# Three gated products of a scan moved from VectorE to GpSimd

**Profile.** How to read it: one execution, slowest core, us unless ns; L and a number is a source line. 1 busy time by engine, 2 the same in 40 slices (tenths; PEclk the granted TensorE clock), 3 DMA queues, 4 the chain that set the end, 5 groups by cost and what they waited for, 6 DMA issues and landing times.

```text
span 193.2 us, 5713 instructions; the slowest of 8 cores (192.6 to 193.2 us)
## 1 busy us (share of the span) xinstructions
PE 182.8 (95%) x1985; PEld 144.7 (75%) x1985; DVE 172.1 (89%) x376; ACT 162.3 (84%) x496; POOL 111.8 (58%) x113
## 2 busy tenths in 40 slices
PE   7998888989999999999999999999999999999991
PEld 5676666766798677888787787797878878797670
DVE  2788979999999999979999999999999889887785
ACT  5569379999999898997999579999999989998630
POOL 1001767799996999993237796695299970030000
PEclk9999999999999999999999999999999999999999
DMA  4899140021000002000000200220000202000011
GB/s 99 223 291 330 26 156 0 0 58 44 16 0 5 2 0 58 3 0 3 2 3 14 45 0 0 58 56 3 0 3 0 61 3 54 3 0 0 3 56 54
DMA packets 4909, 8.37 MB, mean 43 GB/s; under 512 B 1041, under 2 KB 2706, under 8 KB 4882
## 3 DMA queue, kind: packets, MB, share of 16 engines
q1 hardware_dynamic: 4594, 7.89, 15.0%
q10 hardware_dynamic: 288, 0.13, 0.2%
HBM read 5.40 MB, written 0.52 MB: 31 GB/s over the span
## 4 chain that ended last, share of the span: by engine, by line
PE 75%; DVE 10%; ACT 5%; issue 4%; DMA 2%; SPq 1%; POOL 0%; DVEq 0%; ACTq 0%; POOLq 0%
PE ps L564 8%; PE ps L529 8%; PE ps L488 7%; PE ps L520 7%; PE ps L614 5%; PE ps L466 4%; PE ps L545 4%; PE ps L589 3%; PE ps L468 3%; PE ps L467 3%; PE ps L502 3%; PE ps L591 3%; PE ps L590 3%; PE ps L425 3%; PE ps L549 3%
## 5 line engine op out<-in xcount | busy, mean ns | idle before, releaser
L764 ACT ACTIVATE prob<-ps,nmax 128x128 f32<-128x128 f32 x128 | 45.0, 390 | 1.1 <-DVE nmax L1073 1.1
L1303 POOL TENSOR_TENSOR prob<-prob,lrec 128x1024 f32<-128x1024 f32 x13 | 25.5, 1965 | 18.0 <-DVE lrec L1080 17.9
L1299 POOL TENSOR_TENSOR qk_u<-qk_u,rn 128x512 f32<-128x512 f32 x29 | 30.9, 1090 | 2.7 <-DVE qk_u L1116 1.7
L764 ACT ACTIVATION_READ_ACCUMULATOR prob<-ps,nmax 128x1 f32 x128 | 29.5, 231 | 0.0
L1290 POOL TENSOR_TENSOR qk_u<-qk_u,qk_w 128x1024 f32<-128x1024 f32 x11 | 26.2, 2380 | 3.2 <-DVE qk_w L1109 3.2
L1073 DVE TENSOR_REDUCE nmax<-ps 128x8 f32<-128x1024 f32 x16 | 19.5, 1216 | 1.7 <-PE ps L520 1.6
L1099 DVE TENSOR_TENSOR qk_u<-ps,rot 128x1024 f32<-128x1024 f32 x16 | 19.4, 1212 | 0.8 <-ACT qk_sq L702 0.8
L488 PE MATMUL ps<-idf,qk_u 128*128 128x128 f32 x128 | 19.0, 277 | 0.5 <-ACT V L709 0.4
L1109 DVE TENSOR_TENSOR qk_w<-ps,rot 128x1024 f32<-128x1024 f32 x16 | 19.4, 1212 | 0.0
L1060 DVE TENSOR_REDUCE ss<-qk_sq 128x16 f32<-128x1024 f32 x16 | 19.2, 1202 | 0.0
L702 ACT ACTIVATE qk_sq<-ps 128x1024 f32<-128x1024 f32 x16 | 16.7, 1046 | 3.0 <-PE ps L468 2.8
(11 more groups left out here) (146 smaller groups left out, 498.3 us busy)
## 6 DMA issues: line engine op xcount, KB each, us to landing
V<-V SPq DMA_DIRECT2D x16, 128.0 KB, 2.4
wq<-in_wqkv SPq DMA_DIRECT2D x2, 768.0 KB, 6.9
w1s<-in_w SPq DMA_DIRECT2D x2, 341.0 KB, 10.2
x_row<-in_x SPq DMA_DIRECT2D x4, 128.0 KB, 3.7
X<-in_xT SPq DMA_DIRECT2D x1, 512.0 KB, 7.1
wos<-in_wo SPq DMA_DIRECT2D x1, 512.0 KB, 8.3
outT<-X SPq DMA_DIRECT2D x4, 128.0 KB, 1.9
w2s<-in_w SPq DMA_DIRECT2D x1, 384.0 KB, 8.8
```

Source lines behind the costliest of these rows:

```text
L764: last = f(prob[:, t, h, :], ps[:, bank_of[f"s_mm{t}", u] + h // 4, o], ACT.Exp, bias=nmax[:, t, h:h + 1], accum_out=lsum[:, t, h:h + 1])
L1299: g.tensor_tensor(x, x, r, ALU.mult).then_inc(sig[f"{'qk'[which]}_unit{t}"], 1)
L1303: g.tensor_tensor(prob[:, t], prob[:, t], lrec[:, t, :].unsqueeze(2).broadcast_to([128, HEADS, 128]), ALU.mult).then_inc(sig[f"s_norm{t}"], 1)
```

**Timings so far.**

| | before |
|---|---|
| time, median of 3 runs | 195.15 us (195.11 to 195.4) |
| the profiled execution | 194.97 us, span 193.2 us |
| PE (TensorE) busy | 182.8 us (95%) |
| DVE (VectorE) busy | 172.1 us (89%), 376 instructions |
| ACT (ScalarE) busy | 162.3 us (84%) |
| POOL (GpSimd) busy | 111.8 us (58%), 113 instructions |
| granted TensorE clock | 0.995 to 1.0 on all cores |

**Task.**

```python
# x: (32, 256, 128); mod = silu(c) @ wmod gives sa, ca, ga, sb, cb, gb
h = layernorm(x) * (1 + ca) + sa
# first block: a gated scan over the 256 tokens
x_in, z = split(h @ W_in.T); x_in = tanh(x_in); z = sigmoid(z)
dt = sigmoid((x_in @ W_x.T)[..., :1] * W_dt[:, 0] + b_dt)
a = exp(-softplus(dt))                  # = sigmoid(-dt)
y_t = a_t * y_{t-1} + (1 - a_t) * x_in_t
g = y * z                               # the gated product
x = x + ga * (layernorm(g) * gamma + beta + h)
h = layernorm(x) * (1 + cb) + sb
# then two layers: windowed attention (8 heads of 64, window 64)
# with normed and rotated q, k, and a gated FFN of 341 hidden
for l in range(2): h = layer(h, ...)
x = x + gb * h
```

**Change tried.** The steps `b_g.0`, `b_g.1` and `b_g.2` leave VectorE's queue and stand in GpSimd's, around the first residual addition and ahead of the split of the weights. The step is the same instruction with the same two waits. Unit 3's stays on VectorE. All other steps keep their order on every engine.

```diff
     "vector": """
-        ... b_w.0 b_scan.0 b_aggr.3 b_g.0 b_w.1 b_scan.1
-        b_st1.0 b_w.2 b_ag1.0 b_scan.2 b_xn1.0 b_g.1 b_g.2 b_x1.0 b_st1.1 b_ag1.1 b_st2.0 b_ag2.0 b_st1.2 b_ag1.2
+        ... b_w.0 b_scan.0 b_aggr.3 b_w.1 b_scan.1 b_st1.0
+        b_w.2 b_ag1.0 b_scan.2 b_xn1.0 b_x1.0 b_st1.1 b_ag1.1 b_st2.0 b_ag2.0 b_st1.2 b_ag1.2
...
     "gpsimd": """
-        b_xh.0 wq_lo.0 b_xh.1 b_xh.2 rot_set.0 ...
+        b_g.0 b_xh.0 b_g.1 b_g.2 wq_lo.0 b_xh.1 b_xh.2 rot_set.0 ...
...
+            def b_gated(u):
+                B = scan_work(u)
+                pool.wait_ge(sig["b_scan"], u + 1)
+                pool.wait_ge(sig["b_gate"], u + 1)
+                g.tensor_tensor(B["gate"], B["gate"], B["decay"], ALU.mult).then_inc(sig["b_g"], 1)
```

More of the change, by code:

```diff
@@ L104 @@
         silu_set.0 b_stats.0 consts_set.0 b_aggr.0 b_xn0.0 mod_first.0 b_stats.1 b_aggr.1 b_stats.2 b_aggr.2 b_xn0.1
-        b_xn0.2 b_h.1 b_stats.3 outer_set.0 b_h.2 vec_set.0 mod_set.0 b_w.0 b_scan.0 b_aggr.3 b_g.0 b_w.1 b_scan.1
-        b_st1.0 b_w.2 b_ag1.0 b_scan.2 b_xn1.0 b_g.1 b_g.2 b_x1.0 b_st1.1 b_ag1.1 b_st2.0 b_ag2.0 b_st1.2 b_ag1.2
-        b_xn2.0 b_xn1.1 b_hB.0 b_xn0.3 h_lo.0 b_xn1.2 b_x1.1 b_st2.1 b_x1.2 b_ag2.1 qk_ss0.0 rot_u0.0 b_xn2.1 rot_w0.0
-        rot_u1.0 qk_ss1.0 b_st2.2 rot_w1.0 b_ag2.2 b_w.3 rot1.0 b_scan.3 b_xn2.2 b1_set.0 b_g.3 qk_ss1.1 rot_u0.1
@@ L109 @@
[L109 to L123, removed]
@@ L124 @@
-        x_attn.7 c_act2.5 c_st.7 c_ag.7 x_ffn.4 c_na.7 c_nb.7 c_xn.7 o_comp.0 c_act0.6 c_lo.7 c_act1.6 x_ffn.5
-        c_act2.6 o_comp.1 c_act2.7 c_act0.7 c_act1.7 x_ffn.6 o_comp.2 x_ffn.7 o_comp.3""",
-    "gpsimd": """
[L127 to L135, removed]
+        b_xn0.2 b_h.1 b_stats.3 outer_set.0 b_h.2 vec_set.0 mod_set.0 b_w.0 b_scan.0 b_aggr.3 b_w.1 b_scan.1 b_st1.0
@@ new lines @@
+        b_w.2 b_ag1.0 b_scan.2 b_xn1.0 b_x1.0 b_st1.1 b_ag1.1 b_st2.0 b_ag2.0 b_st1.2 b_ag1.2 b_xn2.0 b_xn1.1 b_hB.0
+        b_xn0.3 h_lo.0 b_xn1.2 b_x1.1 b_st2.1 b_x1.2 b_ag2.1 qk_ss0.0 rot_u0.0 b_xn2.1 rot_w0.0 rot_u1.0 qk_ss1.0
+        b_st2.2 rot_w1.0 b_ag2.2 b_w.3 rot1.0 b_scan.3 b_xn2.2 b1_set.0 b_g.3 qk_ss1.1 rot_u0.1 qk_ss0.1 rot_w0.1
+        b_st1.3 b_ag1.3 rot_u1.1 rot_w1.1 s_max1.0 b_xn1.3 s_max0.0 rot_u0.2 b_x1.3 rot_w0.2 b_st2.3 s_rec1.0 qk_ss0.2
+        b_ag2.3 qT1.1 s_rec0.0 qk_ss1.2 b_xn2.3 rot_u1.2 b1_set.1 w1_lo.0 h_hi.3 pT00.0 s_max0.1 rot_w1.2 oT0.0 rot1.2
@@ new lines @@
+        s_max1.1 s_rec0.1 rot_u0.3 rot_w0.3 x_attn.0 qk_ss0.3 c_st.0 s_rec1.1 c_ag.0 rot_u1.3 pT00.1 qk_ss1.3 c_na.0
+        c_nb.0 c_xn.0 rot_w1.3 s_max0.2 rot1.3 c_lo.0 s_max1.2 oT1.1 oT0.1 s_rec0.2 s_norm0.2 v_sb0.3 s_rec1.2
+        x_attn.1 qT1.3 c_act2.0 c_act0.0 c_act1.0 pT00.2 c_st.1 c_ag.1 kT1.3 s_max0.3 pT11.2 c_na.1 x_ffn.0 c_nb.1
+        c_xn.1 w1_lo.1 h_lo.4 oT1.2 s_max1.3 s_rec0.3 c_hi.1 c_lo.1 rot_u1.4 qk_ss1.4 x_attn.2 rot_w1.4 c_st.2
+        rot_u0.4 c_act1.1 c_act0.1 s_rec1.3 c_act2.1 c_ag.2 qk_ss0.4 v_sb1.3 x_ffn.1 rot_w0.4 c_na.2 oT0.3 rot0.4
@@ new lines @@
+        c_nb.2 v_sb0.4 c_xn.2 rot_u0.5 rot_w0.5 qk_ss0.5 c_lo.2 x_attn.3 rot_u1.5 rot_w1.5 qk_ss1.5 c_st.3 c_act2.2
+        c_ag.3 c_act0.2 c_act1.2 s_max0.4 c_na.3 v_sb1.4 c_nb.3 x_ffn.2 c_xn.3 h_hi.6 s_max1.4 c_hi.3 s_rec0.4 c_lo.3
+        v_sb0.5 q_unit1.5 v_sb1.5 kT0.5 s_rec1.4 rot_u1.6 rot_w1.6 qk_ss1.6 c_act0.3 c_act2.3 c_act1.3 rot_u0.6
+        qk_ss0.6 x_ffn.3 pT00.4 s_max0.5 h_lo.7 rot_w0.6 rot0.6 q_unit1.6 s_max1.5 s_rec0.5 rot_u0.7 rot_w0.7 qk_ss0.7
+        s_rec1.5 x_attn.4 rot_u1.7 rot_w1.7 qk_ss1.7 c_st.4 c_ag.4 s_max0.6 oT0.5 c_na.4 oT1.5 c_nb.4 s_max1.6
@@ new lines @@
+        s_rec0.6 c_xn.4 x_attn.5 q_unit1.7 v_sb0.7 qT0.7 s_rec1.6 c_st.5 s_norm1.6 c_lo.4 c_ag.5 s_max0.7 pT11.6
+        c_na.5 pT10.6 c_nb.5 c_xn.5 s_max1.7 oT0.6 s_rec0.7 s_norm0.7 c_hi.5 s_rec1.7 x_attn.6 c_lo.5 pT01.7 c_st.6
+        c_act0.4 c_ag.6 pT00.7 pT10.7 c_act2.4 c_na.6 c_nb.6 c_xn.6 oT0.7 c_act1.4 c_lo.6 c_act0.5 c_act1.5 x_attn.7
+        c_act2.5 c_st.7 c_ag.7 x_ffn.4 c_na.7 c_nb.7 c_xn.7 o_comp.0 c_act0.6 c_lo.7 c_act1.6 x_ffn.5 c_act2.6
+        o_comp.1 c_act2.7 c_act0.7 c_act1.7 x_ffn.6 o_comp.2 x_ffn.7 o_comp.3""",
@@ new lines @@
+    "gpsimd": """
+        b_g.0 b_xh.0 b_g.1 b_g.2 wq_lo.0 b_xh.1 b_xh.2 rot_set.0 b_xh.3 rot_set.1 rot0.0 h_lo.1 qk_clip.0 qk_na.0
+        qk_nb.0 qk_nc.0 q_unit1.0 k_unit1.0 k_unit0.0 q_unit0.0 qk_clip.1 h_lo.2 rot0.1 qk_na.1 qk_nb.1 rot1.1 qk_nc.1
+        q_unit1.1 k_unit1.1 q_unit0.1 k_unit0.1 s_norm1.0 s_norm0.0 qk_clip.2 h_lo.3 rot0.2 qk_na.2 qk_nb.2 qk_nc.2
+        q_unit0.2 k_unit1.2 s_norm0.1 k_unit0.2 s_norm1.1 q_unit1.2 qk_clip.3 rot0.3 qk_na.3 qk_nb.3 qk_nc.3 k_unit0.3
+        q_unit1.3 q_unit0.3 k_unit1.3 s_norm1.2 wq_lo.1 s_norm0.3 rot1.4 s_norm1.3 qk_clip.4 h_lo.5 qk_na.4 qk_nb.4
+        qk_nc.4 k_unit1.4 k_unit0.4 q_unit0.4 q_unit1.4 rot0.5 qk_clip.5 rot1.5 qk_na.5 qk_nb.5 h_lo.6 qk_nc.5
+        k_unit0.5 q_unit0.5 s_norm0.4 s_norm1.4 k_unit1.5 rot1.6 qk_clip.6 qk_na.6 qk_nb.6 qk_nc.6 q_unit0.6 k_unit0.6
+        s_norm0.5 k_unit1.6 s_norm1.5 rot0.7 qk_clip.7 rot1.7 qk_na.7 qk_nb.7 qk_nc.7 q_unit0.7 k_unit0.7 k_unit1.7
+        s_norm0.6 s_norm1.7""",
@@ L1311, in b_residual_h @@
                 g.tensor_tensor(x1, x1, scan_work(u)["rstd"], ALU.add).then_inc(sig["b_xh"], 1)
-            step = {"qk_clip": clip, "qk_na": newton_a, "qk_nb": newton_b, "qk_nc": newton_c, "rot_set": rotation_tables, "b_xh": b_residual_h, "wq_lo": wq_low, "h_lo": h_low}
+            step = {"b_g": b_gated, "qk_clip": clip, "qk_na": newton_a, "qk_nb": newton_b, "qk_nc": newton_c, "rot_set": rotation_tables, "b_xh": b_residual_h, "wq_lo": wq_low, "h_lo": h_low}
             for t in range(TILES):
```

**Effect.** The kernel needs nearly the same time, 0.43% more.

The changed kernel takes 196.01 us (median of 12 runs, 195.8 to 197.19) against 195.29 us for the kernel before beside it (12 runs, 195.06 to 196.04). The ratio is 1.0043, 95% interval 1.003 to 1.0057, so 0.6 to 1.1 us more.

A forecast was written before the change was run, and what follows sets the result against it. The prediction took unit 0's chain of waits to bound the head, not VectorE's work; 0 to -0.1 us, perhaps +0.1 us for the handover, gave 195.1 us, range 194.7 to 195.5 us.

The forecast's parts named there:

- Taking the products from VectorE frees nothing: Kernel head: VectorE loses three products, 1.5 us of work; removing the later pair from the path frees 0 to 0.1 us.
- The handover through GpSimd costs at most 0.1 us: Unit 0's product takes about 0.76 us on GpSimd, transposes stay; handover between engines costs perhaps +0.1 us.
- Everything after keeps its order: Behind the moved products all keeps its order; the sum is 0 to -0.1 us, perhaps +0.1 us from the handover.
- The rival's sizes: Head: GpSimd's products stretch scans and scan inputs by 0.4 us each, using up 0.5 us slack: 195.7 us; slower, chance 0.16.
- VectorE has no gap from 19.6 us on: After unit 0's chain, units 1 and 2 follow on a VectorE without a gap from 19.6 us on.

The follow-up runs named there:

- the changed kernel in both its sets of runs: The changed kernel measured twice against the kernel before, the second time beside the follow-up kernels: ratio 1.0043 first, then 1.0022 (196.06 us against 195.64 us).
- both kernels with memsets: Six one-column memsets added to VectorE in the changed kernel (ratio 1.0045), or to GpSimd in the kernel before (ratio 1.003).

**Why the prediction was wrong.**

The prediction forecast no change (195.1 us, 194.7 to 195.5); the kernel takes 196.01 us against 195.29 us. Below, L890 is VectorE's first instruction of the modulation, the mark from which the head of each core is timed, and the time less the slowest span is the device time less the profiled span of the slowest core.

**The main cause.** Two things, of about the same size. First, GpSimd's work stretches VectorE's instructions beside it: unit 1's scan took 1.10 us beside GpSimd's residual addition instead of 0.69, unit 2's scan input 0.77 us beside a product instead of 0.41. Both lie ahead of unit 0's row moments, for which the logarithm on ScalarE waits. Before, the moments were done 0.48 us before ScalarE's table load let the logarithm begin; of the 0.77 us 0.43 vanish in this slack, and 0.34 us reach unit 0's residual, on each of eight cores. Behind it the kernel is as long as before. Work added to GpSimd with all products left on VectorE gave 0.29 us of it. Second, 0.3 us lie outside every core's span, and come with a longer GpSimd program: six small instructions added to GpSimd in the kernel before raised the time less the slowest span from 1.82 to 2.12 us, as the change does (2.13). Together 0.64 us of the 0.72 between the medians; the interval, 0.6 to 1.1 us, holds it.

Step by step:

- *Taking the products from VectorE frees nothing: right.* The next scan input waits for ScalarE (an idle of 0.59 us in its line), and the residual of unit 0 waits for the transposes (0.59 us). From unit 0's normalised rows to that residual it takes 1.32 us in both kernels (19.57 - 18.25 and 19.98 - 18.66). The profile's chain of waits had charged the products of units 1 and 2 to the path, but they lay in the shadow of the transposes.
- *The handover through GpSimd costs at most 0.1 us: right.* From the start of unit 0's scan to the transposes of its product it takes 1.64 us in both (15.40 - 13.76 and 15.47 - 13.83). They are equal because VectorE's product was itself stretched before (0.75 us). With work added to GpSimd and the product left on VectorE it took 0.40 us, and the transposes came 1.32 us after the scan's start.
- *"Everything after keeps its order", so 0 to -0.1 us: this is the step that failed.* The order stayed, but the durations didn't: the sum put what GpSimd's work does to VectorE's instructions beside it at nothing, and it measured 0.34 us behind the slack. The prediction named the stretch as the way to the slow side and gave it about one chance in six, although its own row showed it: VectorE's product at 14.51 took 0.75 us beside GpSimd's addition, against about 0.38 us each for the two later ones alone. It checked only that the new products fit into GpSimd's idle time, and not which VectorE instructions lie beside them, nor that the addition, pushed back by the first product, would come to lie on a scan.
- *The rival's sizes: right for the stretches, rough in the sum.* It said that GpSimd's products stretch scans and scan inputs by 0.4 us each and that 0.5 us of slack is used up. Measured were 0.41 us, by the residual addition that the first product pushed back, 0.36 us by a product, and a slack of 0.48 us. Two stretches less the slack are 0.3 us, or 195.5 us, not the 195.7 us that it gave.
- *VectorE has no gap from 19.6 us on: too strong.* The trace before has idles of 0.39 us at 25.81 and 0.63 us at 27.57. Nothing of the loss was made up in them.
- *The 0.3 us outside the span:* nothing in the prediction spoke of it. No view of a trace shows it; only the time beside the span does.

The slack was what made the outcome hard to see. With only unit 0's product moved, the scan was stretched by the same 0.41 us, it reached the residual as early as before, and the kernel took 0.9995 of the time before (0.9966 to 1.0023). With the residual addition put behind the products, the scan went back to 0.69 us and the loss of the stretch was gone, but 0.19 us came back as a wait of unit 0's residual for that addition.

How the stretch works can be read from where the instructions end. The stretched scan ends at 16.81 us; less its own 0.69 us that is 16.12, just before the addition ends (15.29 + 0.98 = 16.27). The stretched scan input ends at 17.89; less 0.41 it is 17.48, just before the product ends (16.89 + 0.72 = 17.61). So the later instruction hardly moves until the earlier one is done. It goes the other way too: the addition itself, begun 0.03 us after a scan input of VectorE, took 0.98 us instead of 0.76.

VectorE's instructions with only one operand in SBUF are spared. The normalised rows, read from PSUM, took 0.73 us beside a product (18.66 and 18.71), as before. And a product of a PSUM tile with a table in SBUF takes 1.22 us with no GpSimd instruction beside it or with one that began before it (kernel before, core 7; at 98.74 GpSimd is idle):

```profile
73.98 2.37 POOL L1290 TENSOR_TENSOR qk_u<-qk_u,qk_w 128x1024 f32<-128x1024 f32 x1
74.51 1.22 DVE L1109 TENSOR_TENSOR qk_w<-ps,rot 128x1024 f32<-128x1024 f32 x1
...
98.74 1.22 DVE L1109 TENSOR_TENSOR qk_w<-ps,rot 128x1024 f32<-128x1024 f32 x1
```

The Trainium skill, SBUF — State Buffer, "SBUF: two separate sides", says of the ports that VectorE and GpSimd share that they are an exclusive lock and not a split of bandwidth, held for a whole instruction by whichever began first, and lists VectorE's instructions with two SBUF inputs among those that take it against a GpSimd instruction that reads SBUF. The traces agree, with 1.10 for 0.69 us, and with the 0.73 and 1.22 us that stayed. The Trainium skill, GPSIMD Engine Reference, "8. Key points", names the same contention for VectorE instructions with two SBUF inputs; here it is 0.41 and 0.36 us for the two meetings.

**What to carry to other kernels.**

Before moving an instruction with SBUF operands to GpSimd, lay its place and the place of everything that it pushes back beside VectorE's timeline: each VectorE instruction with two SBUF operands that begins under it waits nearly until it ends. Look in the trace before for one such meeting and price it from there (here 0.75 us for 0.38), then set the sum of the stretches against the slack of the next wait, since one may be free and two not. Work taken from an engine is worth what the next wait allows, here nothing.

Compare each core with itself between two marks of the program, and put the time less the slowest span beside it. A change that adds instructions can cost time that no trace shows.

**What the runs showed of the hardware that was not expected.**

- The time less the slowest core's span takes two levels and nothing between. It is 1.74 to 1.88 us with GpSimd programs of 179 to 182 instructions by the compiler's listing (the kernel before, with work added, with only the first product moved), and 2.03 to 2.20 us at 185 (the changed kernel in both its sets of runs, the one with the residual addition last, and both kernels with memsets). VectorE's program had 533 to 539 instructions, and both 533 and 539 occur at the upper level. Whether the 0.3 us come ahead of the first instruction or behind the last, and why at this length, stays open; lengths of 183 and 184 were not tried.
- Of 8 cores one or two often start the modulation late (L890 at 12.07 to 12.93 us instead of 11.1 to 11.9 us), in kernels with and without the change. In six of the eight profiled executions the slowest core was such a one; it made the 194.3 us span of the page after.
- The same contention decides 0.5 us near 37 us by chance, in kernels with and without the change. A small GpSimd instruction (128x32, 0.26 us elsewhere) waits there for a VectorE product and mostly for the scan behind it too, and takes 1.57 us. On 7 of the 64 profiled cores it slipped in between them and took 1.04 us. Then GpSimd's next products start early enough to lie under unit 3's gated product, which takes 1.21 us instead of 0.41, and the way from unit 0's residual to the end is about 0.5 us longer, on these 7 cores and on no other. None of them is in the profiled executions of the kernel before and of the change, so this is no part of the 0.34 us. Cores 5 (the usual way) and 4 (the other) of one execution, with only the first product moved; L1271 is the small instruction, L1305 the next products, L1039 unit 3's gated product:

```profile
37.16 1.22 DVE L1116 TENSOR_TENSOR qk_u<-qk_u,qk_w 128x1024 f32<-128x1024 f32 x1
37.46 1.57 POOL L1271 TENSOR_TENSOR nwt<-ss,nwt 128x32 f32<-128x32 f32 x1 [0.97 <-ACT nwt L733]
38.30 0.68 DVE L1033 TENSOR_TENSOR_SCAN work<-work 128x256 f32<-128x256 f32 x1
39.66 0.41 DVE L1039 TENSOR_TENSOR work<-work 128x256 f32<-128x256 f32 x1
...
36.41 1.21 DVE L1116 TENSOR_TENSOR qk_u<-qk_u,qk_w 128x1024 f32<-128x1024 f32 x1
36.69 1.04 POOL L1271 TENSOR_TENSOR nwt<-ss,nwt 128x32 f32<-128x32 f32 x1 [0.96 <-ACT nwt L733]
38.85 3.23 POOL L1305 TENSOR_TENSOR qk_u<-qk_u,rn 128x512 f32<-128x512 f32 x3
38.96 1.21 DVE L1039 TENSOR_TENSOR work<-work 128x256 f32<-128x256 f32 x1
```
